# A recurrence and a mixture-of-experts layer on one core: every matmul cut into four column tiles of TensorE

### Which function is being tuned?

```python
xp = jnp.einsum('bld,de->ble', x, Wx)              # B, L, D = 2, 512, 128, float32
def step(h, xt):
    h_new = jnp.tanh(xt + h @ Wh)                  # 512 steps, one after another
    return (h_new, h_new)
_, hs = jax.lax.scan(step, cond, jnp.swapaxes(xp, 0, 1))
hs = jnp.swapaxes(hs, 0, 1)

expert_idx = jnp.argmax(hs @ Wr + br, axis=-1)     # 8 experts
onehot = jax.nn.one_hot(expert_idx, 8)
h = jax.nn.gelu(jnp.einsum('bsd,edh->bseh', hs, W1) + b1, approximate=False)   # hidden 384
y = jnp.einsum('bseh,ehd->bsed', h, W2) + b2
out = x + jnp.einsum('bsed,bse->bsd', y, onehot)
```

### Which lines change?

Each matmul of 128 weight columns is replaced by four of 32 weight columns, which write the four groups of 32 PSUM partitions, with the same moving operand. Where a semaphore was raised once, each of the four raises it, and the waits are for four times the count. The router's matmul, whose 64 weight columns are tokens, goes as two of 32 tokens; the projection of the next chunk, before in halves of the features by halves of the tokens, goes by quarters of the tokens, each in four. The filler per slot is given in moving columns of each group of four, in matmuls of at most 256 columns; beside a slot's passes it is changed from 384 or 320 to 192 or 128 columns, in the projection's slots from 256 to 64 (448 to 256 in the last chunk), and elsewhere kept.

```diff
+TILE, TILES = 32, 4
@@ fill_behind
     if s in S_XP:
-        return 256 if c < LAST else 448
-    return 384 if ROOM[s] < 7 else 320
+        return 64 if c < LAST else 256
+    return 192 if ROOM[s] < 7 else 128
@@ ScalarE
             def step(t, q, s):
-                act.wait_ge(summed, t + 1)
+                act.wait_ge(summed, TILES * (t + 1))
                 nc.scalar.activation(state[:, q, s, :], pre[:, q, s * B:(s + 1) * B], ACT.Tanh).then_inc(s_ready, 1)
@@ TensorE
+            def tiled(out, weights, moving, made, **flags):
+                for i in range(TILES):
+                    own = slice(i * TILE, (i + 1) * TILE)
+                    one = nc.tensor.matmul(out[own], weights[:, own], moving, **flags)
+                    if made is not None:
+                        one.then_inc(made, 1)
+
             def project_x(c, q, i):
-                rows, tokens = divmod(i, 2)
-                rows = slice(rows * D // 2, (rows + 1) * D // 2)
-                own = slice(tokens * N // 2, (tokens + 1) * N // 2)
-                nc.tensor.matmul(pre[rows, q, own], Wx_sb[:, rows], x_of(c)[:, own], start=(i % 2 == 0), stop=True,
-                                 skip_group_check=True)
+                own = slice(i * N // len(S_XP), (i + 1) * N // len(S_XP))
+                tiled(pre[:, q, own], Wx_sb, x_of(c)[:, own], None, start=(i == 0), stop=True, skip_group_check=True)
@@ step
-                nc.tensor.matmul(pre[:, q, s * B:(s + 1) * B], Wh_sb, last, start=False, stop=True,
-                                 skip_group_check=True).then_inc(summed, 1)
+                tiled(pre[:, q, s * B:(s + 1) * B], Wh_sb, last, summed, start=False, stop=True, skip_group_check=True)
@@ keep_busy
                     n = min(left, 2 * D)
-                    nc.tensor.matmul(bank[:, 2 * N:2 * N + n], busy[:, 0, :], stream[:, 0:n], start=True, stop=True)
+                    tiled(bank[:, 2 * N:2 * N + n], busy[:, 0, :], stream[:, 0:n], None, start=True, stop=True)
                     left -= n
@@ ffn_pass
-                    nc.tensor.matmul(z[:, k % 2, 0:N], W1_pair[:, part % 2, own], (hm_hi, hm_lo)[part // 2][:, e, :],
-                                     start=(e == 0 and part == 0), stop=False)
+                    tiled(z[:, k % 2, 0:N], W1_pair[:, part % 2, own], (hm_hi, hm_lo)[part // 2][:, e, :], None,
+                          start=(e == 0 and part == 0), stop=False)
@@ ffn_slot, the router
-                    for i in range(2):
-                        nc.tensor.matmul(z[0:N, 1, 64:64 + E], chunk_hi, Wr_pair[:, i, :], start=(i == 0), stop=False)
-                    nc.tensor.matmul(z[0:N, 1, 64:64 + E], chunk_lo, Wr_low[:, :], start=False, stop=True)\
-                      .then_inc(logits_made, 1)
+                    for i in range(N // TILE):
+                        own = slice(i * TILE, (i + 1) * TILE)
+                        for part in range(2):
+                            nc.tensor.matmul(z[own, 1, 64:64 + E], chunk_hi[:, own], Wr_pair[:, part, :],
+                                             start=(part == 0), stop=False)
+                        nc.tensor.matmul(z[own, 1, 64:64 + E], chunk_lo[:, own], Wr_low[:, :], start=False, stop=True)\
+                          .then_inc(logits_made, 1)
```

More of the change, by code:

```diff
@@ L259, in last_masks @@
                 for half in range(2):
-                    act.wait_ge(mask_copy_made, half + 1)
+                    act.wait_ge(mask_copy_made, TILES * (half + 1))
                     nc.scalar.mul(mask_one[:, half * HALF:(half + 1) * HALF, :], last_mask_copy(half), 1.0)\
                       .then_inc(mask_one_ready, 1)
-                act.wait_ge(onehotT_made, LAST + 1)
+                act.wait_ge(onehotT_made, TILES * (LAST + 1))
                 nc.scalar.mul(onehotT[:, :], z[:, 1, 128:128 + N], UP).then_inc(onehotT_ready, 1)
@@ L273, in ffn_slot @@
                         experts = slice(half * HALF, (half + 1) * HALF)
-                        act.wait_ge(mask_made, 2 * c + half + 1)
+                        act.wait_ge(mask_made, TILES * (2 * c + half + 1))
                         nc.scalar.mul(mask_up[:, experts, :], mask_of(half), UP).then_inc(mask_up_ready, 1)
@@ L277, in ffn_slot @@
                     if s == S_GELU[k]:
-                        act.wait_ge(z_made, KB * c + k + 1)
+                        act.wait_ge(z_made, TILES * (KB * c + k + 1))
                         nc.scalar.activation(g_hi[:, k, :], z[:, k % 2, 0:N], ACT.Gelu, scale=1 / FFN_SCALE)\
@@ L348, in ffn_slot @@
                 if s == S_ROUTE:
-                    dve.wait_ge(logits_made, c + 1)
+                    dve.wait_ge(logits_made, N // TILE * (c + 1))
                     nc.vector.tensor_tensor_reduce(out=logit[:, :], in0=z[0:N, 1, 64:64 + E], in1=br_up[:, :],
@@ L366, in ffn_slot @@
                         experts = slice(half * HALF, (half + 1) * HALF)
-                        dve.wait_ge(mask_made, 2 * c + 1 + half)
+                        dve.wait_ge(mask_made, TILES * (2 * c + 1 + half))
                         nc.vector.scalar_tensor_tensor(hm_hi[:, experts, :], mask_of(half), UP,
@@ L383, in ffn_slot @@
                 elif s == S_HM + 3 and c < LAST:
-                    dve.wait_ge(onehotT_made, c + 1)
+                    dve.wait_ge(onehotT_made, TILES * (c + 1))
                     nc.vector.tensor_scalar(onehotT[:, :], z[:, 1, 128:128 + N], UP, None, ALU.mult)\
@@ L407, in add_residual @@
                     dve.wait_ge(x_loaded, 16)
-                dve.wait_ge(y_made, c + 1)
+                dve.wait_ge(y_made, TILES * (c + 1))
                 dve.wait_ge(stored[q], 8 * (c - q))
@@ L485, in ffn_pass @@
                             pe.wait_ge(onehotT_ready, c + 1)
-                        nc.tensor.matmul(z[:, k % 2, 0:N], b_part[:, k * 128:(k + 1) * 128], onehotT[:, :],
-                                         start=False, stop=True).then_inc(z_made, 1)
-                    else:
-                        nc.tensor.matmul(y[:, 0:N], b_part[:, H:H + D], onehotT[:, :], start=False, stop=True)\
-                          .then_inc(y_made, 1)
+                        tiled(z[:, k % 2, 0:N], b_part[:, k * 128:(k + 1) * 128], onehotT[:, :], z_made,
+                              start=False, stop=True)
+                    else:
+                        tiled(y[:, 0:N], b_part[:, H:H + D], onehotT[:, :], y_made, start=False, stop=True)
                 elif layer == 0:
@@ L513, in ffn_pass @@
                     own = slice((e * KB + k) * D, (e * KB + k + 1) * D)
-                    nc.tensor.matmul(y[:, 0:N], W2_pair[:, part % 2, own], (gm_hi, gm_lo)[part // 2][:, k, e, :],
-                                     start=(k == 0 and e == 0 and part == 0), stop=False)
+                    tiled(y[:, 0:N], W2_pair[:, part % 2, own], (gm_hi, gm_lo)[part // 2][:, k, e, :], None,
+                          start=(k == 0 and e == 0 and part == 0), stop=False)
             def ffn_slot(c, q, s):
@@ L535, in ffn_slot @@
                             own = onehot[:, 0, half * HALF + e:half * HALF + e + 1]
-                            last = nc.tensor.matmul(mask_of(half)[:, e, :], own.to_broadcast([128, 128]),
-                                                    ident16[:, 0:N], start=True, stop=True)
-                        last.then_inc(mask_made, 1)
+                            tiled(mask_of(half)[:, e, :], own.to_broadcast([128, 128]), ident16[:, 0:N],
+                                  mask_made if e == HALF - 1 else None, start=True, stop=True)
                         if c == LAST:
@@ L542, in ffn_slot @@
                                 own = onehot[:, 0, half * HALF + e:half * HALF + e + 1]
-                                last = nc.tensor.matmul(last_mask_copy(half)[:, e, :], own.to_broadcast([128, 128]),
-                                                        ident16[:, 0:N], start=True, stop=True)
-                            last.then_inc(mask_copy_made, 1)
+                                tiled(last_mask_copy(half)[:, e, :], own.to_broadcast([128, 128]), ident16[:, 0:N],
+                                      mask_copy_made if e == HALF - 1 else None, start=True, stop=True)
                 if s == S_MASK + 2:
-                    nc.tensor.matmul(z[:, 1, 128:128 + N], onehot[:, :, :].rearrange("p i e -> p (i e)"),
-                                     ident16[:, 0:N], start=True, stop=True).then_inc(onehotT_made, 1)
+                    tiled(z[:, 1, 128:128 + N], onehot[:, :, :].rearrange("p i e -> p (i e)"), ident16[:, 0:N],
+                          onehotT_made, start=True, stop=True)
                 for layer, k, e, part in passes_behind(s):
@@ L558, in _ @@
             pe.wait_ge(head_x_loaded, 16)
-            nc.tensor.matmul(pre[:, 0, 0:N], Wx_sb, x_of(0), start=True, stop=True)
+            tiled(pre[:, 0, 0:N], Wx_sb, x_of(0), None, start=True, stop=True)
             for s in range(C):
```

### What does the profiler show before the change?

The page is one execution under the profiler, slowest core; times in us unless marked ns, Lnnn a source line. Parts: engine busy times, 40 slices in busy tenths (PEclk is TensorE's granted clock), DMA queues, the critical chain, the costliest instruction groups (busy, mean ns, idle before and its releaser), DMA issues.

```text
span 349.7 us, 11050 instructions
## 1 busy us (share of the span) xinstructions
PE 345.7 (99%) x4815; PEld 275.7 (79%) x4815; DVE 108.3 (31%) x556; ACT 118.8 (34%) x672; POOL 1.1 (0%) x15
## 2 busy tenths in 40 slices
PE   8999999999999999999999999999999999999997
PEld 6678878878787878878878787878878878787776
DVE  1663233232332313233232332313233232332325
ACT  3763333232333333333232333323333232333322
POOL 1000000000000000000000000000000000000000
DMA  7500000000000000000000000000000000000000
GB/s 274 194 1 3 2 6 2 2 6 3 6 2 7 2 2 6 2 7 2 2 6 3 6 2 5 2 4 4 4 4 3 2 7 2 6 2 6 2 2 10
DMA packets 4367, 5.29 MB, mean 15 GB/s; under 512 B 2656, under 2 KB 2912, under 8 KB 4320
## 3 DMA queue, kind: packets, MB, share of 16 engines
q1 hardware_dynamic: 4176, 4.53, 3.8%
q10 hardware_dynamic: 144, 0.07, 0.1%
HBM read 4.07 MB, written 0.52 MB: 13 GB/s over the span
## 4 chain that ended last, share of the span: by engine, by line
PE 98%; DVE 0%; ACT 0%; issue 0%
PE pre L471 38%; PE spare L478 32%; PE y L514 11%; PE z L504 11%; PE pre L460 4%; PE mask L536 1%; PE z L527 1%; PE z L486 0%; PE z L547 0%; ACT mask_one L261 0%; PE z L528 0%; PE y L489 0%; DVE hm_lo L381 0%; DVE busy L425 0%; DVE y_sb L410 0%
## 5 line engine op out<-in xcount | busy, mean ns | idle before, releaser
L471 PEld LDWEIGHTS pre<-state,head_h_sb 128*128 128x128 f32 x1022 | 152.8, 189 | 60.9 <-ACT state L256 23.0
L471 PE MATMUL pre<-state,head_h_sb 128*128 128x2 f32 x1022 | 188.3, 254 | 0.0
L478 PE MATMUL spare<-busy 128*128 128x256 f16 (+2 forms) x1099 | 186.3, 257 | 1.2 <-DVE busy L425 1.2
L256 ACT ACTIVATE state<-pre 128x2 f32<-128x2 f32 x512 | 88.1, 172 | 222.3 <-PE pre L471 222.3
L478 PEld LDWEIGHTS spare<-busy 128*128 128x128 f16 x1099 | 82.0, 104 | 6.1 <-DVE busy L425 1.2
L514 PE MATMUL y<-gm_hi,W_pair 128*128 128x64 f16 x768 | 49.4, 192 | 0.0
L504 PE MATMUL z<-hm_hi,W_pair 128*128 128x64 f16 x768 | 47.1, 192 | 0.0
L504 PEld LDWEIGHTS z<-hm_hi,W_pair 128*128 128x128 f16 x768 | 43.6, 111 | 0.2 <-DVE hm_hi L368 0.2
L514 PEld LDWEIGHTS y<-gm_hi,W_pair 128*128 128x128 f16 x768 | 43.4, 110 | 0.0
L320 DVE CUSTOM_DVE_ANT_0 g_lo<-g,g_hi 128x64 f16<-128x64 f32 x48 | 10.8, 225 | 98.7 <-ACT g L281 98.7
L331 DVE CAST hi<-state 128x32 f16<-128x32 f32 (+2 forms) x48 | 8.4, 175 | 84.9 <-ACT state L256 84.8
(11 more groups left out here) (62 smaller groups left out, 145.1 us busy)
## 6 DMA issues: line engine op xcount, KB each, us to landing
W_sb<-in_W_dram SPq DMA_DIRECT2D x3, 512.0 KB, 4.8
W_sb<-in_W_dram SPq DMA_DIRECT2D x6, 256.0 KB, 6.2
out_dram<-y_sb SPq DMA_DIRECT2D x16, 32.0 KB, 1.5
x_sb<-in_xT_dram SPq DMA_DIRECT2D x1, 480.0 KB, 7.1
b_sb<-in_bias_dram SPq DMA_DIRECT2D x1, 256.0 KB, 7.3
head_x_sb<-in_head_x_dram SPq DMA_DIRECT2D x1, 96.0 KB, 2.3
head_h_sb<-in_head_h_dram ACTq DMA_DIRECT2D x1, 65.0 KB, 2.5
small_sb<-in_small_dram SPq DMA_DIRECT2D x1, 8.0 KB, 7.0
```

The lines of the kernel that those rows point to most:

```text
L256: nc.scalar.activation(state[:, q, s, :], pre[:, q, s * B:(s + 1) * B], ACT.Tanh).then_inc(s_ready, 1)
L471: nc.tensor.matmul(pre[:, q, s * B:(s + 1) * B], Wh_sb, last, start=False, stop=True, skip_group_check=True).then_inc(summed, 1)
L478: nc.tensor.matmul(bank[:, 2 * N:2 * N + n], busy[:, 0, :], stream[:, 0:n], start=True, stop=True)
```

### How long did it take before?

| what | value |
|---|---|
| median of 3 runs | 352.9 us (351.93 to 353.07) |
| the profiled execution | 351.72 us, of which the span is 349.7 us |
| granted TensorE clock, mean | 1.000 |
| PE busy | 345.7 us (99%), 4815 matmuls |
| PEld busy (weight loads) | 275.7 us (79%) |
| ScalarE busy | 118.8 us (34%) |
| VectorE busy | 108.3 us (31%) |
| chain that ended last | PE 98%; L471, the steps' matmul, 38%; L478, the filler, 32%; L514 and L504, the passes, 11% each |

### What happened to the run time?

Change in run time: +48.5%.

| | before | after |
|---|---|---|
| median of 3 runs | 352.9 us (351.93 to 353.07) | 524.23 us (520.86 to 526.02) |
| span of the profiled execution | 349.7 us | 522.2 us |
| granted TensorE clock, mean | 1.000 | 0.622 |
| PE busy, matmuls | 345.7 us (99%), 4815 | 361.6 us (69%), 17888 |

The ratio is 1.485, 95% interval 1.473 to 1.498: the kernel became slower by almost half. PE's busy time grew by 16 us only. What is new is idle time.

The account below looks back on a forecast made before the run. The recurrence was taken as the bound: 512 rounds of 0.64 us, 328 us, plus 25 us. Faster loads gain 0.16 us a round, further tiles cost 0.06, leaving 0.10, or 51 us: 300 us, range 264 to 352.

Parts of the forecast that it names:

- the instruction stream: TensorE's program: 37 packets at 1.06 us per 16 KB; four times as much about 150 us, below the span, no stall.
- The chain of the steps: The recurrence: 512 rounds of weight load, matmul and Tanh at 0.64 us, 328 us, bind the kernel before.
- The gain of side-by-side tiles: Step's load pair falls from 0.30 to 0.13 us with four tiles together; matmul ends near 0.22, 0.16 earlier.
- What the increments take back: Each step's extra issue and four increments before the Tanh: about 20 ns per further tile, 0.06 us a round.
- The rival named for the slower side: Tiles don't run together or pairs have an issue floor: 20 ns a quarter gives about 420 us; slower overall 0.21.

### Why was the prediction wrong?

The prediction was 300 us, range 264 to 352, with 0.76 for faster. The kernel takes 524.2 us.

**The main cause is the supply of TensorE's instructions.** The change makes four loads and four matmuls of each one, 35,776 instructions with the smaller filler in place of 9,630, and the program comes in blocks of 16 KB, about 256 instructions: 139 in place of 37. Where TensorE had to wait for them, blocks came about every 3.6 us, 14 ns an instruction (23,024 pairs of load and matmul in 650 us, in a kernel at the full clock), and at that pace the 17,888 pairs take about 505 of the 522 us. With nothing changed in the kernel after but its filler cut into smaller pieces, more instructions for the same columns, it took 713.9 us with 195 blocks, at the full clock. With the expert layer's passes alone put back to whole matmuls, 84 blocks, it took 341.1 us, less than the 352.9 before. In the kernel after, TensorE stood for 152 us in 121 pauses with no releaser, which is 88% of the 172.5 us that the span grew. Of the pauses over 0.3 us, 119 of 125 ended between 1.2 and 1.6 us behind the landing of a block. The Trainium skill, "Runtime: NRT & Kernel Launch", under Instruction fetch mechanics, says that each engine's program is refilled in blocks of 16 KiB, 256 instructions, which these packets agree with; it adds that crossing a block's boundary is mostly hidden, which holds before, at 9.5 us a block, and does not hold in the kernel after, at 3.76 us a block, where the measurement decides.

**The step that failed** is the one on the instruction stream: the prediction took the time that one packet was under way, 1.06 us, for the time that a block costs, came to 150 us for four times as many and expected no stall there. After, the packets still take about 1.1 us each (1.8% of 16 engines' span of 522 us, by 139), but they follow each other every 3.65 us, in the middle case. The missing 2.5 us lie between one packet and the next: about 1.4 us from the landing until TensorE goes on, and 1.1 us from there until the next packet starts. Before, a block was wanted only every 9.5 us, so its rows held no price for a block beyond that bound. The time of one packet's transfer is no upper bound of that price, and the sum should have carried that term as unknown: at 9.5 us by 139 blocks it could have been anything up to 1,300 us.

**The chain of the steps,** 512 rounds of weight load, matmul and Tanh, was read rightly for the kernel before. With the passes whole and the rest tiled, the supply hardly binds ("issue" is 2% of the chain), and the rounds, most of them of 0.61 us, set the time again.

**The gain of side-by-side tiles** was nearly right. It was drawn from the loads: 107 ns for one of 32 weight columns, by a line through the two sizes that the kernel before had, and 0.13 us for the step's eight, running together. One took 108 ns where the step alone was tiled. The eight took 0.16 us, where the whole ones took 0.30, and the step's matmuls ended at 0.24 us against 0.38, where 0.22 was forecast.

**What the increments take back** was mis-sized. The prediction said that it took half of the gain of 0.16 us back, but its sum charged 0.06 us a round for all further tiles, and forecast a round of 0.54 us. The Tanh started 0.15 us behind the last matmul, and 0.04 before, so 0.11 went, and a round took 0.61 us. With one increment in place of four a round early in the kernel after took 0.53 us, so three increments cost 0.08 us, 27 ns each. The Trainium skill, "TensorE: Matmul & The Clock Gate", under "The cost: per-tile semaphore tail", gives 26.3 ns for each increment that a tile makes, and the trace agrees. With the passes whole, and so with enough instructions, the tiles that stay were worth 12 us of the 53 that were forecast.

**The rival named for the slower side,** that the tiles don't run together or each pair has an issue floor, had the right direction and the wrong mechanism. It feared 20 ns for each quarter of a pass. 28 quarters ran in 0.39 us at the full clock (32.17 us into the kernel after), one alone takes about 0.20, so a further one takes 7 ns, and 28 quarters together little more than the 0.36 us of seven whole passes in the kernel before.

**The half clock** (0.62 on average, one of the two levels being half) goes with the loss but isn't its cause: the kernel whose filler was cut finer, 713.9 us, paused most and had 1.0 throughout. In the kernel after it can cost little, since a pair took 28.7 ns at a clock of 0.59 and 28.2 in that kernel at 1.0, 9 us over the whole. With the filler alone put back to whole matmuls, the clock was 0.54, PE was busy 93% and the kernel took 491.0 us; there the half clock seems to be the limit, which no run at the full clock confirms. Why the clock fell is not shown.

### What carries over to other kernels?

Count an unrolled engine's instructions as a resource with a rate of its own: here 256 of them about every 3.6 us, 14 ns each, so a change that multiplies small instructions needs its count set against the time, and "issue" in the chain with the instruction queue's packets beside it is where a shortage is read. The transfer time of a thing that comes in blocks is no price for the block, as the time between one block and the next can be longer. Where several instructions in order lead to one wait, let only the last one raise the semaphore, and then look at what else in the round is nearly as long: here, with the step alone tiled, the time was 350.2 us with four increments and 349.5 with one, as the end of the whole filler, and no longer the Tanh, is read as holding the round.

### What was not expected of the hardware?

- The instruction stream held TensorE to nearly the same pace, 28.7 and 28.2 ns for a pair of load and matmul, at a clock of 0.59 and of 1.00.
- TensorE went on about 1.4 us behind the landing of a block of instructions, at either of these clocks (1.41 and 1.38 us in the middle case), and the next block started 1.1 us later.
- The clock's behaviour stays open. In the kernel after it was full (2.4 GHz) until about 35 us and half (1.2 GHz) from 35 to 40 us; PE had been busy for 3.11 us of the last 5 before the fall, after 4.54 of the 5 before those. The kernel with filler by 64 columns had PE busy for only 55% of its span and kept the full clock. The kernel with whole filler beside tiled work had it busy for 4.11 and 3.86 us of the 5 when it fell, and had half the clock from there nearly to its end, with PE busy 93% of its span:

```profile
30.00:35.00 5.00, 4.11 (x241) 3.10 (x243) 1.57 (x7) 1.29 (x9) 0.00 (x0) 1.00 0.01 3
35.00:40.00 5.00, 3.86 (x201) 2.81 (x190) 1.20 (x7) 1.11 (x8) 0.00 (x0) 0.65 0.03 7
40.00:45.00 5.00, 4.90 (x188) 3.29 (x177) 0.91 (x4) 1.25 (x8) 0.00 (x0) 0.50 0.01 3
```

- No run shows what happens in these 1.4 and 1.1 us, or whether they could be shortened.
